# A transformer block with routed experts on one core: value projection in column halves between head groups, statistics one tile ahead, last head group whole

## The edit

- The loads of the three projection weights are cut into column halves, in the order value, query, key for the first half and then for the second; so are their splits.
- The patch product goes through its last two chunks tile by tile instead of chunk by chunk, and the first layer norm's steps are reordered.
- The value projection of the first half stays ahead of the groups. The four pieces of the second half go one each ahead of group 0 and behind the queries and keys of groups 1 to 3.
- The splits change engines and places: GpSimd makes the low part of the first value half, VectorE that of the second, GpSimd those of queries and keys.
- The last group goes through the softmax whole; its output is made in one piece.
- The output projection is reordered. The light experts' product back is made one output bank after the other, behind the branch, and each bank is copied out when its own product is done.
- Ten filler matmuls ahead of and between the first transposes become two, and one between the last outputs goes.

```diff
 # SyncE
-            for i, w in enumerate((wv_d, wq_d, wk_d)):
-                sp.dma_start(stage3[:, i], w.rearrange("k p n -> p k n")).then_inc(w_in[i], 16)
...
+            load_columns(0, wv_d, 0)
+            sp.dma_start(consts[:, :], consts_d).then_inc(const_in, 16)
+            load_columns(1, wq_d, 0)
+            load_columns(2, wk_d, 0)
+            load_columns(0, wv_d, 1)
...
+            load_columns(1, wq_d, 1)
+            load_columns(2, wk_d, 1)
 # TensorE
+            for c in range(KP - 2):
...
+            for t in range(NT):
+                for c in range(KP - 2, KP):
+                    pe.wait_ge(tok_hi_ok, 2 * c + 2)
+                    pe.wait_ge(tok_lo_ok, 2 * c + 2)
+                    for p in range(3):
+                        mm = patch_product(c, p, t)
+                mm.then_inc(tok_mm, 1)
...
+            value_half(0, 0)
+            transpose_tile(0, 2, X1_BANK[2])
+            value_half(1, 0)
+            transpose_tile(0, 3, X1_BANK[3])
+            value_half(2, 0)
+            value_half(3, 0)
...
             query_key(0)
-            pe.wait_ge(q_ok, 1)
-            project(1, 1, 6, q_mm)
-            scores(0)
-            pe.wait_ge(k_ok, 1)
-            project(1, 2, 7, k_mm)
-            for g in range(NG - 2):
-                if g >= 1:
-                    scores(g)
-                query_key(g + 2)
+            pe.wait_ge(w_hi_v, 2)
+            pe.wait_ge(w_lo_v[1], 1)
+            pe.wait_ge(early_ok, 1)
+            value_half(0, 1)
+            for g in range(NG):
+                scores(g)
+                if g < NG - 1:
+                    query_key(g + 1)
+                if g < NT - 1:
+                    value_half(g + 1, 1)
                 if g >= 2:
                     values(g - 2)
...
+            for g in range(NG - 2):
+                output(g, [0, 1])
+            values(NG - 2)
+            pe.wait_ge(sc_out, NG - 1)
             for g in range(3):
+                output(g, [2, 3])
+            output(NG - 2, [0, 1])
+            values(NG - 1)
+            for g in range(3, 5):
+                output(g, [2, 3])
             output(NG - 1, [0])
             output(NG - 1, [1])
+            for g in range(5, NG):
+                output(g, [2, 3])
 # ScalarE
+            high_columns(0, 0, wv_hi, w_hi_v)
             root(0, 0)
+            high_columns(1, 0, wqk_hi[:, 0], w_hi_q)
             root(0, 1)
...
             act.wait_ge(wu_in, 16)
             for g in range(NG):
-                if 1 <= g < NG - 2:
-                    query_key(g + 2)
+                if g < NG - 1:
+                    query(g + 1)
                 split_hi(wu_hi[:, g, :], wu_raw[:, g, :], wu_hi_ok)
+                if g < NG - 1:
+                    key(g + 1)
...
             act.wait_ge(light_mm, 1)
-            act.wait_ge(down_mm, n + PEEL)
-            for m in range(KD):
-                nc.scalar.activation(o_sb[:, m, :], banks[4 + m], ACT.Copy).then_inc(out_ok, 1)
+            nc.scalar.activation(o_sb[:, 0, :], banks[4], ACT.Copy).then_inc(out_ok, 1)
+            act.wait_ge(light_mm, 2)
+            nc.scalar.activation(o_sb[:, 1, :], banks[5], ACT.Copy).then_inc(out_ok, 1)
 # VectorE, last group
-            normalised(NG - 1, slice(0, HALF), NG)
+            row_sum(NG - 1)
+            dve.wait_ge(ri_ok, NG)
+            tt(pn[:, :, :], pr[:, (NG - 1) % 2], ri[:, :].unsqueeze(2).broadcast_to([P, A8, BLOCK]),
+               ALU.mult).then_inc(pn_last, 1)
+            dve.wait_ge(pn_last, 1)
+            turned(NG - 1)
             o_low(NG - 2)
-            normalised(NG - 1, slice(HALF, A8), NG + 1, lambda: o_low_half(0))
+            o_low(NG - 1)
```

More of the change, by code:

```diff
@@ L255, in vit_block @@
         cb_mm = sem("cb_mm")
-        w_in = [sem(f"w_in{i}") for i in range(3)]
+        w_in = [[sem(f"w_in{i}_{half}") for half in range(2)] for i in range(3)]
         wu_in = sem("wu_in")
@@ L277, in vit_block @@
         rt_lo_ok = sem("rt_lo_ok")
[L278 to L281, removed]
+        v_mm = [sem(f"v_mm{half}") for half in range(2)]
+        v_ok = [sem(f"v_ok{half}") for half in range(2)]
         q_mm = sem("q_mm")
@@ L370, in vit_block @@
         X2_BANK = [2, 3, 6, 7]
-        LAST_BANK = [5, 4]
         def v_bank(t, half):
-            return 2 * half + t % 2
+            return t if half == 0 else 4 + t % 2
         block = ctx.enter_context(nc.Block())
@@ L483, in _, with patch_product @@
             keep_warm(1, 7)
-            for c in range(KP):
+            def patch_product(c, p, t):
+                return pe.matmul(banks[t][:, 0:D], (xp_hi, xp_lo, xp_hi)[p][:, c, t * P:(t + 1) * P],
+                                 (wt_hi, wt_hi, wt_lo)[p][:, c, :], start=False, stop=(c == KP - 1 and p == 2))
+            for c in range(KP - 2):
                 pe.wait_ge(tok_hi_ok, 2 * c + 2)
@@ L491, in _ @@
                     for t in range(NT):
[L492 to L496, removed]
+                        patch_product(c, p, t)
+            for t in range(NT):
[5 more added lines that the diff above has]
+                mm.then_inc(tok_mm, 1)
             def transpose_tile(nth, t, bank):
@@ L505, in value_half @@
             def value_half(t, half):
[L506 to L510, removed]
+                if half == 0:
+                    pe.wait_ge(xt_hi_ok, t + 1)
+                    pe.wait_ge(h_ready, t + 1)
+                elif t >= 2:
+                    pe.wait_ge(v_ok[1], t - 1)
                 cols = slice(half * BANK, (half + 1) * BANK)
@@ L513, in value_half @@
                     p, k = i // KD, i % KD
-                    if i == 2 * KD:
+                    if half == 0 and i == 2 * KD:
                         pe.wait_ge(xt_lo_ok, t + 1)
@@ L518, in value_half @@
                     mm = pe.matmul(banks[v_bank(t, half)], xs, ws, start=(i == 0), stop=(i == 3 * KD - 1))
-                mm.then_inc(v_mm_a if half == 0 else v_mm_v, 1)
+                mm.then_inc(v_mm[half], 1)
             pe.wait_ge(const_in, 16)
-            keep_warm(6, 6)
+            keep_warm(1, 6)
             transpose_tile(0, 0, X1_BANK[0])
-            keep_warm(2, 6)
+            keep_warm(1, 6)
             transpose_tile(0, 1, X1_BANK[1])
-            keep_warm(1, 6)
             pe.wait_ge(w_hi_v, 1)
@@ L588, in output @@
             def output(g, tiles=range(NT)):
-                half = tiles[0] // 2 if g == NG - 1 else 0
-                pe.wait_ge(o_hi_ok, g + 1 + half)
+                pe.wait_ge(o_hi_ok, g + 1)
                 if g < NG - LAST:
@@ L593, in output @@
                 else:
-                    pe.wait_ge(o_lo_last, g - (NG - LAST) + 1 + half)
+                    pe.wait_ge(o_lo_last, g - (NG - LAST) + 1)
                 pe.wait_ge(wu_hi_ok, g + 1)
@@ L604, in output @@
                         mm.then_inc(u_mm, 1)
-            pe.wait_ge(w_hi_ok, 2)
-            pe.wait_ge(w_lo_q, 1)
-            pe.wait_ge(w_lo_k, 1)
             def query_key(g):
-                if g >= 1:
+                if g % (NG // 2) == 0:
+                    half = g // (NG // 2)
+                    pe.wait_ge(w_hi_q, half + 1)
+                    pe.wait_ge(w_lo_q, half + 1)
+                if g == 0:
+                    pe.wait_ge(xt_lo_ok, NT)
+                else:
                     pe.wait_ge(q_ok, g)
                 project(g, 1, 6, q_mm)
+                if g % (NG // 2) == 0:
+                    pe.wait_ge(w_hi_k, half + 1)
+                    pe.wait_ge(w_lo_k, half + 1)
                 if g >= 1:
@@ L616, in query_key @@
                 project(g, 2, 7, k_mm)
+            pe.wait_ge(sel_ok, 1)
+            pe.wait_ge(xt_lo_ok, 1)
+            pe.matmul(banks[X1_BANK[0]][0:1, 0:RANKED], number, early_col[:, :], start=True,
+                      stop=True).then_inc(early_mm, 1)
             query_key(0)
-            pe.wait_ge(q_ok, 1)
-            project(1, 1, 6, q_mm)
-            scores(0)
-            pe.wait_ge(k_ok, 1)
-            project(1, 2, 7, k_mm)
-            for g in range(NG - 2):
-                if g >= 1:
-                    scores(g)
-                query_key(g + 2)
+            pe.wait_ge(w_hi_v, 2)
[8 more added lines that the diff above has]
+                    value_half(g + 1, 1)
                 if g >= 2:
                     values(g - 2)
-            scores(NG - 2)
-            values(NG - 4)
-            scores(NG - 1)
             pe.wait_ge(q_ok, NG)
             pe.wait_ge(k_ok, NG)
+            for g in range(NG - 2):
+                output(g, [0, 1])
+            values(NG - 2)
+            pe.wait_ge(sc_out, NG - 1)
             for g in range(3):
[L637 to L642, removed]
-                output(g, [2, 3])
[L644 to L650, removed]
+                output(g, [2, 3])
             output(NG - 2, [0, 1])
-            output(NG - 2, [2])
+            values(NG - 1)
+            for g in range(3, 5):
+                output(g, [2, 3])
             output(NG - 1, [0])
```

(128 more changed lines are left out.)

106 lines of the change are left out of this document (28 added, 78 removed).

## The program it belongs to

```python
h = patches @ tok_W.T + tok_b                       # 512 x 768 @ 768 x 256
xn = layernorm(h)
q, k, v = xn @ w_q, xn @ w_k, xn @ w_v              # 16 heads of 64, rows of 16 tokens attend causally
att = softmax(mask(q @ k.T / 64))
h = h + (att @ v) @ w_u + b_u
h = h + experts(layernorm(h)) + shared(layernorm(h))
```

## Where the time went without the edit

| what | before |
|---|---|
| time, median of 3 runs | 153.38 us |
| profiled execution, its own time | 152.99 us |
| its span | 151.1 us |
| TensorE matmul busy | 139.8 us (93%) |
| VectorE busy | 98.8 us (65%) |
| ScalarE busy | 76.2 us (50%) |
| GpSimd busy | 55.9 us (37%) |
| mean granted TensorE clock | 0.987 of full speed |

### Its profile

The page is one execution under the profiler, slowest core; times in us unless marked ns, Lnnn a source line. Parts: engine busy times, 40 slices in busy tenths (PEclk is TensorE's granted clock), DMA queues, the critical chain, the costliest instruction groups (busy, mean ns, idle before and its releaser), DMA issues. The chain is left out here.

```text
span 151.1 us, 2715 instructions
## 1 busy us (share of the span) xinstructions
PE 139.8 (93%) x926; PEld 107.1 (71%) x928; DVE 98.8 (65%) x249; ACT 76.2 (50%) x151; POOL 55.9 (37%) x60
## 2 busy tenths in 40 slices
PE   6799999979999999996896989999999999999990
PEld 1699577857877778775796967686745689768660
DVE  2493893695639999999999598187647753315600
ACT  5598449654324646656243545567625444332502
POOL 7000601994103337544751003932453905320200
PEclk9959999999999999999999999999999999999999
DMA  2999985750000000008894000060033270000003
GB/s 26 354 385 412 395 283 222 231 188 0 0 4 0 2 0 4 0 2 279 272 329 165 4 2 0 9 201 0 4 104 122 98 172 10 4 0 0 0 9 139
DMA packets 8146, 16.74 MB, mean 111 GB/s; under 512 B 1185, under 2 KB 3106, under 8 KB 8130
## 3 DMA queue, kind: packets, MB, share of 16 engines
q1 hardware_dynamic: 8130, 16.55, 32.2%
HBM read 15.96 MB, written 0.59 MB: 110 GB/s over the span
## 5 line engine op out<-in xcount | busy, mean ns | idle before, releaser
L1145 POOL TENSOR_TENSOR ex_lo<-xp,ex_hi 128x512 fp32r<-128x512 f32 (+1 forms) x16 | 17.5, 1108 | 24.1 <-ACT ex_hi L897 24.1
L1358 DVE SCALAR_TENSOR_TENSOR sc<-score_ps,consts 32x256 f32<-32x256 f32 (+1 forms) x36 | 13.7, 390 | 5.6 <-PE score_ps L565 5.1
L551 PE MATMUL bank<-xt_hi,wqk_hi 128*128 128x512 f32 x32 | 13.3, 415 | 1.0 <-DVE wqk_lo L1239 1.0
L551 PE MATMUL bank<-xt_hi,wqk_lo 128*128 128x512 f32 x32 | 12.7, 396 | 0.0
L551 PE MATMUL bank<-xt_lo,wqk_hi 128*128 128x512 f32 x32 | 12.7, 396 | 0.0
L1414 DVE STREAM_TRANSPOSE p_t<-pn 32x256 f32<-32x256 f32 x28 | 12.2, 434 | 0.3
L573 PE MATMUL bank<-p_t,v_sb 128*64 128x128 f32 x128 | 9.0, 280 | 3.0 <-DVE p_t L1414 2.9
L1176 POOL TENSOR_TENSOR pn<-pr,ri 128x256 f32<-128x256 f32 x7 | 4.3, 616 | 18.3 <-DVE ri L1406 18.3
L573 PEld LDWEIGHTS bank<-p_t,v_sb 128*64 128x64 f32 x128 | 6.8, 136 | 5.4 <-DVE p_t L1414 3.5
L897 ACT ACTIVATE ex_hi<-xp 128x512 fp32r<-128x512 f32 (+1 forms) x16 | 8.0, 518 | 3.9 <-PE bank L725 3.1
L1009 ACT ACTIVATE q_t<-bank 128x512 f32<-128x512 f32 x8 | 4.8, 598 | 9.8 <-PE bank L551 9.8
(11 more groups left out here) (235 smaller groups left out, 384.0 us busy)
## 6 DMA issues: line engine op xcount, KB each, us to landing
light_w<-expert_weights SPq DMA_DIRECT2D x10, 384.0 KB, 4.3
xp<-expert_weights SPq DMA_DIRECT2D x8, 384.0 KB, 3.2
xp<-patches_t SPq DMA_DIRECT2D x6, 256.0 KB, 3.9
stage<-w_v SPq DMA_DIRECT2D x1, 1024.0 KB, 6.2
stage<-w_q SPq DMA_DIRECT2D x1, 1024.0 KB, 8.5
stage<-w_k SPq DMA_DIRECT2D x1, 1024.0 KB, 12.0
stage<-w_u SPq DMA_DIRECT2D x1, 1024.0 KB, 6.1
stage<-combine_rows SPq DMA_DIRECT2D x4, 256.0 KB, 3.1
```

Source lines behind the costliest of these rows:

```text
L551: mm = pe.matmul(banks[bank], ws, xs, start=(i == 0), stop=(i == 3 * KD - 1))
L1145: pool.tensor_tensor(dst, src, hi.bitcast(F32), ALU.subtract).then_inc(done, 1)
L1358: ins = dve.scalar_tensor_tensor(out=dst, in0=block, scalar=SCORE_SCALE, in1=masks, op0=ALU.mult, op1=ALU.add)
```

## Timing with the edit

Faster: a run takes 3.4% less time than it did.

The changed kernel took 148.22 us (median of four runs, 147.57 to 148.47) against 153.38 us before: a ratio of 0.9657, with a 95% interval of 0.9617 to 0.9698. The time lies inside the predicted range, 2.5 us above the predicted value; the gain was 5.2 us where 7.7 were forecast. One of the kernels further down, with queries and keys projected two groups ahead again, had three of its ten runs in a slow state, and its times leave these out.

What follows compares the result with a forecast made beforehand. VectorE was taken to pace the kernel from the first scores on. These come about 8.5 to 9 us earlier, 1 to 1.5 is given back, last group and tail even: 153.4 - 7.7 = 145.7 us, between 143.7 and 148.8.

Steps and rivals of the forecast that it cites:

- VectorE paces the middle at 5.12 us a group: Between first scores and last output: VectorE, not TensorE, sets the pace, mask steps 5.12 us apart without idle time.
- What counts is when the first scores reach VectorE: Start of VectorE's chain: the first scores' arrival, at 38.35 us before, was taken to set the time.
- Three value pieces and a query projection leave the stretch, 5.9 us: TensorE ahead of the first scores: three value pieces (4.4 us) and the second query projection (1.45 us) leave.
- The wait for the split weights mostly goes, 1.0 us: TensorE ahead of the first scores: the wait for the split key weights mostly goes, 1.0 us.
- The tile order of the patch product brings the first statistics 1.7 us forward: Patch product by tiles: the first tile's statistics begin some 1.7 us earlier, an estimate.
- Groups 0 to 2 give back 1 to 1.5 us: Groups 0 to 2: TensorE with a value piece needs 5.5 us, more in group 2, against VectorE's 5.12; loses 1 to 1.5.
- The last group taken whole is even: Last group: taken whole it costs VectorE less, but its output comes in one piece; held even.
- The tail is zero: Kernel's end: half a copy saved, some taken back by the branch ahead of the last product; zero.
- The rival: ScalarE's order holds the first scores at 37.1 us, and the time is 154.8 us: ScalarE's load waits hold first scores at 37.1 us; moved pieces only load groups 0 to 2; 154.8 us; slower: 0.04.
- 8.8 us were forecast up to the first scores: Stretch up to the first scores: about 8.5 to 9 us saved together, first scores near 28.3 instead of 37.1.

## Review

### Why the prediction held in direction and range, and came out 2.5 us too low

The measured gain of 5.2 us has one main cause: the softmax chain of VectorE, which takes a group each 5.12 us and paces the kernel through the middle, starts earlier in the changed kernel, since less of TensorE's work stands ahead of the *second* group's scores. That group's mask step moved from 43.83 to 37.94 us, 5.9 us. The two parts of it were taken out of the changed kernel one at a time. With queries and keys projected two groups ahead of the scores again, as in the kernel before, it took 150.30 us, 2.1 us more by the medians (3.0 by the ratios to the kernel before, run beside each), and the second mask came 3.0 us later, counted from the end of the patch product. With the four value pieces of the second half all made ahead of the first scores, it took 150.21 us, 2.0 us more (2.7 by the ratios), and the second mask came 3.6 us later. From before to after the second mask came 6.8 us earlier by that count. The two do not add up to that: each is 12 matmuls, 2.8 us, and the rest of the 3.6 is mostly a wait of 0.73 us that the changed kernel hides. Another 1.6 us of the 6.8 lie between the end of the patch product and the first value piece (2.78 us before, 1.14 after), which neither of these runs changed back; for that part, see the tile order below.

Point by point, as the prediction went:

- **VectorE paces the middle at 5.12 us a group.** Right from the fourth group's mask on, behind which its mask steps stand 5.12 us apart without idle time. Up to there TensorE sets the distances, 5.48, 5.48 and 6.50 us; in the kernel before it set the first one, 5.48 us too.
- **What counts is when the first scores reach VectorE.** Wrong, though the number was not hurt. Between the first and the second mask VectorE waits for TensorE (2.85 us in both kernels), so a move of the first alone changes nothing. With GpSimd's query split held back until VectorE's value split was done, the first mask came 0.75 us later by the same count, the second 1.4 us earlier, and the kernel took 146.32 us, 1.9 us less than the changed one. The first scores served as a stand-in only because 18 matmuls of 128x512 stand between first and second scores in both kernels: three half projections before, two and a value piece after.
- **Three value pieces and a query projection leave the stretch, 5.9 us.** The sizes held (0.23 us a matmul). But the prediction priced the projection order as something that always pays. With that order alone put into the kernel before, the time went from 152.94 to 152.44 us (the 95% interval of the ratio is 0.9935 to 1.0004, so perhaps nothing), and the second mask came 1.2 us earlier instead of the 2.8 that twelve matmuls cost, as TensorE then idled 0.73 us twice, waiting for ScalarE's copy of the keys. A value piece between keys and scores hides that wait; the two parts of the change need each other.
- **The wait for the split weights mostly goes, 1.0 us.** Wrong, and the largest single miss: a new wait of 1.32 us took its place. TensorE now waits for the low part of the second value half, which VectorE makes in 2.67 us where the same shape had taken 1.23. GpSimd ran a split of its own from 26.10 to 28.50 us, and VectorE's, begun at 26.92, ended 1.1 us behind that. In two further kernels that kept this overlap, VectorE's split again ended 1.08 and 1.09 us behind GpSimd's. With the two kept apart VectorE's took 1.21 us, the wait was gone and the kernel took 146.32 us. The Trainium skill, SBUF — State Buffer, section "Who interferes with whom", states this as a rule: a VectorE instruction with both inputs in SBUF contends with a GpSimd instruction that reads SBUF, by an exclusive lock. By that rule, the traces agree, in both directions: where VectorE's split began 0.02 us ahead of GpSimd's, VectorE took 1.20 us and GpSimd 3.45 instead of 2.40. The old wait of 1.02 us for the split key weights looks like the same collision. These are the two splits in the kernel before:

```profile
25.83 4.63 POOL L1145 TENSOR_TENSOR wqk_lo<-stage,wqk_hi 128x2048 fp32r<-128x2048 f32 x1 [7.87 <-ACT wqk_hi L897]
28.80 3.82 DVE L1239 TENSOR_TENSOR wqk_lo<-stage,wqk_hi 128x2048 fp32r<-128x2048 f32 x1
```

At twice the 1.2 us of half its size, an estimate, VectorE's would have ended near 31.2, ahead of the end of the value projection (31.7), and TensorE would not have waited. No run tested this.
- **The tile order of the patch product brings the first statistics 1.7 us forward.** The size held against the product's own end (0.3 us ahead of it before, 2.1 after), but in the profiled run the product ended 0.95 us later, so 0.85 us were seen. With the last two chunks put back chunk by chunk for all tiles, the median showed nothing (148.28 us, two of four runs at 147.43), while the one trace showed 1.56 us at the second mask, with a lower granted clock for a few microseconds (0.50 to 0.66) and without the collision of the splits. What the order is worth in time stays open.
- **Groups 0 to 2 give back 1 to 1.5 us.** Too little: 1.73 us from the first scores to the last mask. The terms were right and the sum was not. A group with a piece was put at 5.5 us against VectorE's 5.12, and group 2, with the product with the values as well, at 6.5; 5.48 and 6.50 were measured. From the first mask to the second nothing is lost, as the kernel before took 5.48 us there too; the other two give 0.4 and 1.4, so 1.8 us by the prediction's own terms.
- **The last group taken whole is even.** It cost 0.45 us from the last mask to the last output matmul. This was read from the two traces and not isolated.
- **The tail is zero.** Wrong: it gave 0.9 us. One copy of 0.60 us is left behind the last matmul instead of two of 1.09 together, the second transfer starts that much earlier, and the branch in front showed no gap.
- **The rival: ScalarE's order holds the first scores at 37.1 us, and the time is 154.8 us.** It did not come, but it was near. ScalarE did wait 2.94 us for the load of the output weights before it copied group 1's queries:

```profile
35.03 0.60 ACT L998 ACTIVATE q_t<-bank 128x512 f32<-128x512 f32 x1 [2.94 <-DMA stage<-w_u]
...
35.83 0.59 ACT L1002 ACTIVATE k_t<-bank 128x512 f32<-128x512 f32 x1
```

The copy of the keys ended at 36.42, 0.3 us ahead of the second scores at 36.73, since a value piece stood in between. With the two splits apart it ended at 34.23, 0.1 us ahead of the second scores at 34.33, so a further gain ahead of them would likely meet this load soon.

In sum, 8.8 us were forecast up to the first scores and 5.9 came. Of the missing 2.9, 0.95 are the later end of the patch product in that run and some 1.5 the wait that was forecast to go by 1.0 us and grew by about 0.5, with a shorter one of 0.17 us near it. The other terms nearly cancel: 0.6 us more lost in groups 0 to 2 and 0.45 at the last group, against 0.9 won in the tail. That makes 3.1 us, the forecast 7.7 against the 4.6 of the two profiled spans. By the medians the gain was 5.2, so some 0.6 us of the miss belong to these two executions.

### What to carry to other kernels

Find the step at which the pacing engine's idle time ends, not its first step: work taken from ahead of that one moves the whole chain, work taken from ahead of an earlier one may move nothing. When an order is tightened, look at what had stood between a producer and its reader on another engine: a copy of 0.6 us is hidden only as long as other work fills it, and moved work can be that filler. When splits are handed to another engine, set the two engines' instructions side by side in time first: here two such splits ran one after the other, and it cost 1.3 us of waiting.

### What the runs showed of the hardware that was not expected

VectorE and GpSimd did not slow each other by a share; one waited for the other to end. VectorE's 128x1024 split took 1.20 to 1.23 us when it began first or alone and 2.67 us when begun 0.82 us into one of GpSimd's of 2.40 us; GpSimd's took 3.45 us when begun 0.02 us behind VectorE's.

How long TensorE keeps a slow pace in the first microseconds differs from trace to trace of nearly the same instructions. In the kernel after, groups of four matmuls of 128x256 stood 0.85 us apart until 11.4 us and 0.48 us after 12.2, although the granted clock is given as 1.00 there:

```profile
8.89 1.05 PE L492 MATMUL score_ps<-wu_hi,o_hi 128*128 128x256 f32 x4
9.74 1.05 PE L492 MATMUL score_ps<-wu_hi,o_lo 128*128 128x256 f32 x4
10.60 1.05 PE L492 MATMUL score_ps<-wu_lo,o_hi 128*128 128x256 f32 x4
...
12.62 0.64 PE L492 MATMUL score_ps<-wu_lo,o_hi 128*128 128x256 f32 x4
13.10 0.64 PE L492 MATMUL score_ps<-wu_hi,o_hi 128*128 128x256 f32 x4
```

In the trace of the kernel before, the same slow pace, from 8.1 to 10.7 us, goes with a granted clock of 0.50 (1.2 GHz). So a slow clock that the reading leaves out is the likely cause in the kernel after, but not shown. In the kernel with all value pieces made ahead of the first scores, the same change of pace came at 8.8 us, and the patch product ended 1.4 us earlier. That is more than some of the effects above, and the reason for counting from its end. The Trainium skill, TensorE: Matmul & The Clock Gate, section "What's actually happening", says that the number of slow matmuls at a kernel's start varies between runs of the same kernel; by that, the traces agree, with the change of pace at 8.8 us in one and near 12 in another, though these are single executions of different kernels.
